# One graph-attention layer on one core: VectorE's order of work in a slot with a projection

## The chip, the cores and the metric

The kernel runs on one core of one Trainium2 chip. The metric is device time in microseconds (us), measured over the whole launch. A core has TensorE (PE; PEld is its weight load), VectorE (DVE), ScalarE (ACT), GpSimd (POOL) and SyncE (SP), which run their own instruction streams and meet at semaphores. TensorE writes its results to PSUM banks, of which there are eight.

## The reference

`x` is 8192 x 128, `adj` 8192 x 8192 with zeros and ones. With batch statistics over the rows:

```
Hn   = (x - mean) * rsqrt(var + 1e-5) * gamma + beta
Hx   = Hn @ Wt + bt
e    = sigmoid(Hx @ Hx.T)
Am   = where(ceil(adj * 0.01) > 0, e, -9e15);  diagonal = 1.0
Aw   = softmax(Am, axis=1)
out1 = leaky_relu(Hn @ W1 + b1)
out2 = leaky_relu(Aw @ (Hn @ W2 + b2))
out  = layernorm(x + concat(out1, out2))
```

## The kernel before, in words

The 8192 rows are 16 groups of 512 (`NG`), each of 4 blocks of 128. Since `e` is symmetric, a tile of scores for a pair of groups (i, j) serves rows i and rows j. The pairs stand in `VISITS`: first (0, 0), then for each j the pairs (0, j) and (j, j), so that new groups come in one by one, and then all the others. A visit is two units (`UT`) of half a tile, 128 x 1024, and the main loops of TensorE, ScalarE and VectorE go over slots k, one unit each, 272 in all. In the text "diagonal" units are those of a pair (j, j), "off" units the others.

What a unit u needs, with the names of the code: TensorE's `make_scores` (L608 to L612; three matmuls for each half, since Hx is held as an fp16 upper and lower part, and a small one at L611 in a diagonal unit), made three slots ahead (`LAG`); ScalarE's `tanh` (L352, one for each half) and `expo` (L357), which together give the weight exp(sigmoid); VectorE's `split` (L442), which makes the fp16 remainder in place, taken one slot ahead; TensorE's `transpose_adj` (L629), 8 transposes of the adjacency tile into `adj_t`; VectorE's first mask `mask_i` (L449), which multiplies weights and transposed adjacency into `p_i`; TensorE's `product_i` (L635 to L637, 24 matmuls). An off unit also has VectorE's second mask `mask_j` (L460) into `p_j`, TensorE's `transpose_p` (L664), ScalarE's `copy_out` (L366) and TensorE's `product_j`. `flush_row` and `flush_column` (L475, L483, L486) move finished sums out of PSUM.

Groups 2 to 15 are projected inside the loops, one every four slots: `projected(k)` is k // 4 + 2 where k is a multiple of four. TensorE issues `project_hx` (L587) and `project_g` (L595) at the end of slot k. In slot k + 1 ScalarE makes the upper part of Hx (`upper_hx`, L337), which waits for both, and at the slot's end, behind tanh and exp of unit k + 1 + 3, the upper part of g (`upper_g`, L342). VectorE makes the lower part of Hx (`lower_hx`, L417), which waits for ScalarE's upper one; adds the biases (`bias_g`, L428), which waits for `project_g`; and makes the lower part of g (`lower_g`, L435), which waits for `upper_g`. With k = 4m the slot k + 1 is the second unit of a diagonal visit, so it has no `mask_j`, and slot k + 2 begins a new off visit.

The projections share three PSUM banks with the scores, in the order of `sc_order`: the scores of unit k + 3, then Hx, then g, then the scores of k + 4. A bank is free once it has been read: the second half of the scores of unit k + 4 waits for `lower_hx` (`lo_made`), the first half of unit k + 5 for `bias_g` (`og_made`).

TensorE's order in a slot k is: `transpose_p(k - 1)`, `make_scores(k + 3)`, `product_j(k - 1)`, `transpose_adj(k + 1)`, `product_i(k)`, projections. `transpose_adj(k + 1)` waits for `mask_i(k)`, because there is one `adj_t`:

```
                if u:
                    pe.wait_ge(masked_i, u)
```

GpSimd computes the first output half of a group from `og` (`first_half`, L245 to L251, after `bias_g`) and sets the diagonal of the adjacency tiles (L258); later it does the layer norm of finished groups. SyncE issues the loads of adjacency (L208, L214) into a ring of three visits; a load waits for the transposes and second masks that read the ring's slot before.

Of the kernel before, what the change touches and what calls it, by code (L numbers as in the profile page):

```python
# [23 lines left out]
def gnn_kernel(nc, x, adj, gamma, beta, Wt, bt, W1, b1, W2, b2, out):  # L24
# [36 lines left out]
    def is_off(u):  # L61
        return 0 <= u < U and VISITS[u // UT][0] != VISITS[u // UT][1]
# [12 lines left out]
    def projected(k):  # L75

        i = k // 4 + 2
        return i if k >= 0 and k % 4 == 0 and i < NG else None

    ctx = ExitStack()  # L80
    with ctx:
# [307 lines left out]
        def _(dve):  # L389
# [25 lines left out]
            def lower_hx(i):  # L415
                dve.wait_ge(hi_made, i + 1)
                stt(out=hx[:, (2 * i + 1) * GW:(2 * i + 2) * GW], in0=hx_bank[i][:, :], scalar=bts,  # L417
                    in1=hx[:, 2 * i * GW:(2 * i + 1) * GW], op0=ALU.add, op1=ALU.subtract).then_inc(lo_made, 1)

            def bias_g(i):  # L420

                dve.wait_ge(og_ready, i + 1)
                if i:
                    dve.wait_ge(out1_made, i)
                    dve.wait_ge(ghi_made, i)
                    dve.wait_ge(glo_made, i)
                bias = b12[:, :].rearrange("p (o n) -> p o n", o=1).to_broadcast([P, GB, 2 * DH])
                tt(og[:, :, :], g_bank[i][:, :].rearrange("p (b n) -> p b n", b=GB), bias, ALU.add  # L428
                   ).then_inc(og_made, 1)

            def lower_g(i):
                dve.wait_ge(og_made, i + 1)
                dve.wait_ge(ghi_made, i + 1)
                b = slice(i * GB, (i + 1) * GB)
                stt(out=g[:, b, DH + 1:GC], in0=og[:, :, DH:2 * DH], scalar=GS, in1=g[:, b, 0:DH],  # L435
                    op0=ALU.mult, op1=ALU.subtract).then_inc(glo_made, 1)

            def split(u):

                dve.wait_ge(exp_done, u + 1)  # L440
                f = f_b[:, u % NF, :]
                tt(f.bitcast(F16)[:, 0::2], f, f.bitcast(BF16)[:, 1::2], ALU.subtract).then_inc(split_done, 1)  # L442

            def mask_i(u):
                dve.wait_ge(split_done, u + 1)
                dve.wait_ge(adjt_ready, u + 1)
                if u >= 2:
                    dve.wait_ge(prod_i_done, u - 1)
                stt(out=p_i[:, u % 2, :], in0=adj_t[:, :], scalar=0.0, in1=f_b[:, u % NF, :],  # L449
                    op0=ALU.is_gt, op1=ALU.mult).then_inc(masked_i, 1)  # L450

            def mask_j(u):
                o = OFF[u]
                v, t = divmod(u, UT)
                if t == 0:
                    dve.wait_ge(adj_loaded[v % RING][1], 16 * loads_of(v, 1))
                if o >= 2:
                    dve.wait_ge(pt_ready, 2 * (o - 1))
                blk = ring[:, v % RING, 1, 2 * t:2 * t + 2, :].rearrange("p b n -> p (b n)")
                stt(out=p_j[:, o % 2, :], in0=blk, scalar=0.0, in1=f_b[:, u % NF, :],  # L460
                    op0=ALU.is_gt, op1=ALU.mult).then_inc(masked_j, 1)
# [7 lines left out]
            def flush_row(i, u):  # L469
                dve.wait_ge(prod_i_done, u + 1)  # L470
                if i == 0:
                    nc.vector.tensor_copy(group(i), sums(acc_i)).then_inc(flushed, 1)
                    return
                dve.wait_ge(flushed, flush_no[("i", i)])
                tt(group(i), sums(acc_i), group(i), ALU.add).then_inc(flushed, 1)  # L475

            def flush_column(v, u):
                i, j = VISITS[v]
                dve.wait_ge(prod_j_done, OFF[UT * v + UT])
                if i == 0:  # L480

                    dve.wait_ge(prod_i_done, u + 1)
                    nc.vector.tensor_copy(group(j), sums(acc_j)).then_inc(flushed, 1)  # L483
                    return
                dve.wait_ge(flushed, flush_no[("j", v)])
                tt(group(j), sums(acc_j), group(j), ALU.add).then_inc(flushed, 1)  # L486
# [5 lines left out]
            split(0)  # L492
            for k in range(U + 1):
                i = projected(k - 1)
                if i is not None:
                    lower_hx(i)
                if k + 1 < U:
                    split(k + 1)
                if i is not None:
                    bias_g(i)  # L500
                if k - 1 in ROW_END:
                    flush_row(ROW_END[k - 1], k - 1)
                if k < U:
                    mask_i(k)
                if is_off(k):
                    mask_j(k)
                if k == 0:
                    bias_g(1)
                    lower_g(1)
                if i is not None:  # L510
                    lower_g(i)
                if k - 1 in COL_END:
                    flush_column(COL_END[k - 1], k - 1)
# [212 lines left out]
```

## Time and profile before

| | us |
|---|---|
| median of 3 runs (lowest, highest) | 1224.55 (1224.0, 1225.17) |
| the profiled execution | 1224.49 |
| its span, first to last instruction | 1222.7 |
| TensorE matmul busy in it | 1142.3 (93%) |
| VectorE busy | 1051.6 (86%) |
| ScalarE busy | 920.8 (75%) |
| GpSimd busy | 457.7 (37%) |

The mean granted TensorE clock is 0.973 of full speed. A timeline row has start, duration, engine, line, operation and operands, and in brackets the idle time before it with what ended it. Ends of matmuls are modelled, and the next item starts a little ahead of the modelled end of the one before.

### The profile page before, as it was taken

Reading aid. Unit: us, or ns where it says so; the run is one execution under the profiler, and the core shown is the slowest. Engines: PE = TensorE matmul, PEld = TensorE weight load, DVE = VectorE, ACT = ScalarE, POOL = GpSimd, SP = SyncE. Lnnn points to the kernel's source line nnn. Section 1 sums busy time; section 2 is a strip of 40 time slices with the busy share of each in tenths; the row PEclk is TensorE's granted clock in tenths of the full one; section 3 lists DMA queues with packets and bytes.
Section 4 is the critical chain, followed back from the end, with each engine's and each line's share of the span. In section 5 each row is a group of like instructions: output and inputs, shape, how many; then the busy total and the mean of one; then the engine's idle time right before and its main releaser. Section 6 shows DMA issues by size and latency. Waiting matters only on the chain.

```text
span 1222.7 us, 42039 instructions
## 1 busy us (share of the span) xinstructions
PE 1142.3 (93%) x18308; PEld 919.1 (75%) x18308; DVE 1051.6 (86%) x1035; ACT 920.8 (75%) x1345; POOL 457.7 (37%) x495
## 2 busy tenths in 40 slices
PE   5878787878899999999999999999999999999993
PEld 4556565656688888888888888888888888888882
DVE  4767767676999999999999999999999999999996
ACT  3657565656788888888888888888888888888881
POOL 1422323232280018005303504506226172666896
PEclk8899898989999999999999999999999999999997
DMA  9354545454698888888888888888888888888861
GB/s 281 104 173 139 173 141 171 142 171 142 227 286 263 256 256 267 261 249 267 261 254 258 268 259 249 277 250 254 270 251 270 253 271 255 261 266 257 268 195 36
DMA packets 147416, 279.74 MB, mean 229 GB/s; under 512 B 5472, under 2 KB 15328, under 8 KB 147232
## 3 DMA queue, kind: packets, MB, share of 16 engines
q1 hardware_dynamic: 145040, 273.43, 73.2%
q8 instruction: 145, 2.38, 0.7%
q0 software_dynamic: 1040, 3.41, 0.7%
q10 hardware_dynamic: 1152, 0.20, 0.1%
q14 instruction: 39, 0.32, 0.1%
HBM read 272.83 MB, written 4.19 MB: 227 GB/s over the span
## 4 chain that ended last, share of the span: by engine, by line
PE 72%; DVE 1%; issue 0%; POOL 0%; ACTq 0%; ACT 0%; DVEq 0%
PE pt_ps L664 16%; PE adj_t L629 8%; PE sc L612 8%; PE sc L609 8%; PE sc L608 8%; PE acc_j L636 4%; PE acc_i L636 4%; PE acc_j L637 4%; PE acc_j L635 4%; PE acc_i L637 4%; PE acc_i L635 4%; DVE res L550 0%; DVE f_b L539 0%; DVE p_i L449 0%; POOL f_b L317 0%
## 5 line engine op out<-in xcount | busy, mean ns | idle before, releaser
L442 DVE TENSOR_TENSOR f_b<-f_b 128x1024 f16<-128x1024 f32 x272 | 389.1, 1430 | 1.6 <-ACT f_b L357 1.6
L352 ACT ACTIVATE f_b<-sc 128x512 f32<-128x512 f32 x544 | 324.9, 598 | 82.3 <-PE sc L612 67.7
L366 ACT COPY p_t<-pt_ps 128x512 f32<-128x512 f32 x480 | 257.9, 589 | 143.4 <-PE pt_ps L664 143.2
L449 DVE SCALAR_TENSOR_TENSOR p_i<-adj_t,f_b 128x1024 f32<-128x1024 bf16 x272 | 330.4, 1215 | 1.8 <-DVE f_b L442 1.7
L357 ACT ACTIVATE f_b<-f_b,cols 128x1024 f32<-128x1024 f32 x272 | 313.7, 1153 | 8.9
L460 DVE SCALAR_TENSOR_TENSOR p_j<-ring,f_b 128x1024 f32<-128x1024 f32 x240 | 299.1, 1246 | 0.0
L664 PE MATMUL pt_ps<-ident_f,p_j 128*128 128x128 f32 x1920 | 256.6, 277 | 0.0
L608 PE MATMUL sc<-xt 128*128 128x512 f16 x544 | 211.3, 388 | 13.6 <-DVE xt L417 12.8
L609 PE MATMUL sc<-xt 128*128 128x512 f16 x544 | 211.2, 388 | 0.0
L612 PE MATMUL sc<-xt 128*128 128x512 f16 x544 | 210.6, 387 | 0.0
L664 PEld LDWEIGHTS pt_ps<-ident_f,p_j 128*128 128x128 f32 x1920 | 206.0, 141 | 0.2
L636 PE MATMUL acc_i<-g,p_i 128*128 128x64 f16 x1936 | 204.2, 195 | 0.0
L635 PE MATMUL acc_j<-g,p_t 128*128 128x65 f16 x1920 | 201.3, 193 | 2.9 <-ACT p_t L366 2.9
L635 PE MATMUL acc_i<-g,p_i 128*128 128x65 f16 x1936 | 203.7, 193 | 0.0
L637 PE MATMUL acc_i<-g,p_i 128*128 128x65 f16 x1936 | 203.1, 193 | 0.0
L635 PEld LDWEIGHTS acc_j<-g,p_t 128*128 128x128 bf16 x1920 | 179.2, 97 | 31.7 <-ACT p_t L366 3.9
L636 PE MATMUL acc_j<-g,p_t 128*128 128x64 f16 x1920 | 201.7, 195 | 0.0
L637 PE MATMUL acc_j<-g,p_t 128*128 128x65 f16 x1920 | 200.6, 192 | 0.0
L636 PEld LDWEIGHTS acc_j<-g,p_t 128*128 128x128 bf16 x1920 | 178.3, 97 | 27.8
L629 PE MATMUL adj_t<-ident_bf,ring 128*128 128x128 bf16 x2176 | 169.2, 222 | 32.2 <-DVE p_i L449 32.1
L288 POOL TENSOR_TENSOR rden<-acc_s,minus_one 128x4 f32<-128x4 f32 x13 | 14.8, 1136 | 492.5 <-DVE acc_s L475 480.1
L635 PEld LDWEIGHTS acc_i<-g,p_i 128*128 128x128 bf16 x1936 | 181.1, 97 | 0.0
(105 smaller groups left out, 1679.2 us busy)
## 6 DMA issues: line engine op xcount, KB each, us to landing
ring<-in_adj_dram SPq DMA_DIRECT2D x256, 1024.0 KB, 5.5
res<-in_x_dram SPq DMA_DIRECT2D x8, 512.0 KB, 7.5
out_dram<-res POOLq DMA_DIRECT2D x13, 256.0 KB, 3.9
out_dram<-res SPq DMA_DIRECT2D x1, 768.0 KB, 4.1
wt<-in_L_gnn_Wt_dram ACTq DMA_DIRECT2D x1, 64.0 KB, 6.3
w<-in_L_gnn_W_dram ACTq DMA_DIRECT2D x2, 32.0 KB, 6.4
b<-in_L_gnn_b_dram ACTq DMA_DIRECT2D x2, 32.0 KB, 6.0
cols<-in_L_gnn_gamma_dram ACTq DMA_DIRECT2D x1, 0.5 KB, 2.9
```

The source lines that it names most:

```text
L352: nc.scalar.activation(f_b[:, u % NF, h * GW:(h + 1) * GW], sc[sc_no[("s", u, h)] % NSC][:, :], ACT.Tanh, scale=0.5 / (HS * HS)).then_inc( ...
L357: nc.scalar.activation(f_b[:, u % NF, :], f_b[:, u % NF, :], ACT.Exp, scale=0.5, bias=exp_bias).then_inc(exp_done, 1)
L442: tt(f.bitcast(F16)[:, 0::2], f, f.bitcast(BF16)[:, 1::2], ALU.subtract).then_inc(split_done, 1)
L449: stt(out=p_i[:, u % 2, :], in0=adj_t[:, :], scalar=0.0, in1=f_b[:, u % NF, :], op0=ALU.is_gt, op1=ALU.mult).then_inc(masked_i, 1)
L460: stt(out=p_j[:, o % 2, :], in0=blk, scalar=0.0, in1=f_b[:, u % NF, :], op0=ALU.is_gt, op1=ALU.mult).then_inc(masked_j, 1)
L608: mm(o[:, :], j_hi, hx[:, hi:hi + GW], start=True, stop=False)
L609: mm(o[:, :], j_hi, hx[:, lo:lo + GW], start=False, stop=False)
L612: mm(o[:, :], j_lo, hx[:, hi:hi + GW], start=False, stop=True).then_inc(scores_ready, 1)
L635: mm(acc[:, col:col + AC], hi, g[:, gblk, 0:AC], start=first, stop=False, skip_group_check=True)
L636: mm(acc[:, col:col + DH], hi, g[:, gblk, AC:GC], start=False, stop=False, skip_group_check=True)
L637: return mm(acc[:, col:col + AC], lo, g[:, gblk, 0:AC], start=False, stop=True, skip_group_check=True)
L664: m = nc.tensor.transpose(pt_ps[h][:, b * P:(b + 1) * P], p_j[:, o % 2, c:c + P], ident_f[:, :])
```

## The change

In VectorE's loop the lower half of Hx and the biases of a projected group move behind the split of the next unit, the row flush and the first mask. `lower_g` and everything on the other engines stay where they are.

```
             split(0)
             for k in range(U + 1):
                 i = projected(k - 1)
-                if i is not None:
-                    lower_hx(i)
                 if k + 1 < U:
                     split(k + 1)
-                if i is not None:
-                    bias_g(i)
                 if k - 1 in ROW_END:
                     flush_row(ROW_END[k - 1], k - 1)
                 if k < U:
                     mask_i(k)
+                if i is not None:
+                    lower_hx(i)
+                    bias_g(i)
                 if is_off(k):
                     mask_j(k)
```

## Rows read from the trace of the kernel before

**Rows 1.** The page: the span, and TensorE's busy tenths in 40 slices

```profile
span 1222.7 us, 42039 instructions
...
PE   5878787878899999999999999999999999999993
```

**Rows 2.** Windows: busy us of each engine (instructions), granted clock, DMA share, GB/s

```profile
core 0: us, PE busy (x) PEld busy (x) DVE busy (x) ACT busy (x) POOL busy (x), PEclk, DMA share, GB/s
85.59:104.86 19.27, 15.93 (x230) 11.87 (x230) 14.21 (x15) 12.50 (x19) 5.55 (x8) 1.00 0.51 165
185.44:205.73 20.29, 17.20 (x230) 12.66 (x230) 14.21 (x15) 12.39 (x19) 5.24 (x8) 0.92 0.50 156
105.00:305.00 200.00, 169.45 (x2287) 125.79 (x2288) 141.94 (x140) 123.40 (x179) 52.40 (x80) 0.91 0.49 156
189.90:193.30 3.40, 3.40 (x33) 2.02 (x30) 3.40 (x3) 0.60 (x1) 2.42 (x3) 0.50 0.05 20
```

**Rows 3.** The line of `lower_hx`: its instructions and VectorE's idle time before them

```profile
L417 DVE SCALAR_TENSOR_TENSOR xt<-sc,cols,xt x14: 750/751/751, 43.9 to 307.4; 128x512 f16<-128x512 f32 x14
...
  ACT xt L337: 81.7, 16
```

**Rows 4.** Timeline of VectorE, two starts of `lower_hx` and one repeat

```profile
85.59 0.75 DVE L417 SCALAR_TENSOR_TENSOR xt<-sc,cols,xt 128x512 f16<-128x512 f32 x1 [5.92 <-ACT xt L337]
...
104.86 0.75 DVE L417 SCALAR_TENSOR_TENSOR xt<-sc,cols,xt 128x512 f16<-128x512 f32 x1 [4.87 <-ACT xt L337]
...
185.44 0.75 DVE L417 SCALAR_TENSOR_TENSOR xt<-sc,cols,xt 128x512 f16<-128x512 f32 x1 [5.88 <-ACT xt L337]
186.11 1.34 DVE L442 TENSOR_TENSOR f_b<-f_b 128x1024 f16<-128x1024 f32 x1
187.34 0.68 DVE L428 TENSOR_TENSOR og<-sc,b 128x512 f32<-128x512 f32 x1
...
189.36 0.47 DVE L435 SCALAR_TENSOR_TENSOR g<-og,g 128x256 f16<-128x256 f32 x1 [0.21 <-ACT g L342]
189.75 1.38 DVE L442 TENSOR_TENSOR f_b<-f_b 128x1024 f16<-128x1024 f32 x1
191.01 1.22 DVE L449 SCALAR_TENSOR_TENSOR p_i<-adj_t,f_b 128x1024 f32<-128x1024 bf16 x1
192.13 1.43 DVE L460 SCALAR_TENSOR_TENSOR p_j<-ring,f_b 128x1024 f32<-128x1024 f32 x1
...
196.22 1.22 DVE L460 SCALAR_TENSOR_TENSOR p_j<-ring,f_b 128x1024 f32<-128x1024 f32 x1
```

**Rows 5.** Timeline of TensorE in the same repeat

```profile
181.46 0.61 PE L629 MATMUL adj_t<-ident_bf,ring 128*128 128x128 bf16 x8
...
186.25 0.39 PE L608 MATMUL sc<-xt 128*128 128x512 f16 x1 [0.91 <-DVE xt L417]
...
189.29 0.27 PE L629 MATMUL adj_t<-ident_bf,ring 128*128 128x128 bf16 x2 [2.17 <-DVE p_i L449]
...
193.26 0.41 PE L612 MATMUL sc<-xt 128*128 128x512 f16 x1
193.50 0.27 PE L629 MATMUL adj_t<-ident_bf,ring 128*128 128x128 bf16 x2
```

**Rows 6.** Timeline of TensorE in the repeat from 85.59, and behind the last `lower_hx`

```profile
89.45 0.22 PE L629 MATMUL adj_t<-ident_bf,ring 128*128 128x128 bf16 x1 [2.18 <-DVE p_i L449]
...
90.63 0.38 PE L608 MATMUL sc<-xt 128*128 128x512 f16 x1
...
92.45 0.23 PE L629 MATMUL adj_t<-ident_bf,ring 128*128 128x128 bf16 x1 [0.24 <-DVE p_i L449]
...
314.25 0.23 PE L629 MATMUL adj_t<-ident_bf,ring 128*128 128x128 bf16 x1 [0.23 <-DVE p_i L449]
```

**Rows 7.** Timeline of ScalarE: exp of the unit, and the upper part of g

```profile
187.79 1.15 ACT L357 ACTIVATE f_b<-f_b,cols 128x1024 f32<-128x1024 f32 x1
188.85 0.41 ACT L342 ACTIVATE g<-og 128x256 f16<-128x256 f32 x1
```

**Rows 8.** Timeline of GpSimd: the last leaky instruction of the group

```profile
191.75 0.73 POOL L251 TENSOR_TENSOR res<-res,leak 128x256 f32<-128x256 f32 x1
```

More of the change, by code:

```diff
@@ L494, in _ @@
                 i = projected(k - 1)
-                if i is not None:
-                    lower_hx(i)
                 if k + 1 < U:
                     split(k + 1)
-                if i is not None:
-                    bias_g(i)
                 if k - 1 in ROW_END:
@@ L504, in _ @@
                     mask_i(k)
+                if i is not None:
+                    lower_hx(i)
+                    bias_g(i)
                 if is_off(k):
```

## The prediction

> **What bounds the kernel now.** I read the split of the span by stages first, then the moved instructions' own line, then the timelines of the engines over one repeat of the pattern. The span is 1222.7 us, and TensorE's slices read 7 to 9 tenths for its first quarter and 9 behind it [rows 1]. The first part is the stage with projections, where TensorE is busy 84% of the time (169.45 of the 200 us from 105) [rows 2]; the edit touches only that. There, 14 of the second instruction `lower_hx` start between 43.9 and 307.4 us [rows 3], one every four slots, so a repeat takes (307.4 - 43.9) / 13 = 20.27 us. Whatever a repeat loses or gains is carried to the end, since TensorE is the bound behind.
>
> VectorE sits idle ahead of each `lower_hx`: 81.7 us over 16 of them [rows 3], 5.88 us in the repeat shown, which starts at T = 185.44 [rows 4]. That looks like a gain for whoever puts work there, so the question is who waits for that work. In the repeat at T = 185.44 TensorE waits twice: 0.91 us for `lower_hx` before the second half of the scores at 186.25, and 2.17 us for the first mask before the adjacency transposes at 189.29 [rows 5]. It then goes without a rest to the next `lower_hx`. Here the third thing must be read, the granted clock. It is 0.50, the lower of its two levels (1.2 GHz), from 189.90 to 193.30 [rows 2], right behind the second wait. The repeat from 85.59 to 104.86 has the same 2.18 us wait but no fall: clock 1.00, and 19.27 us long, against 20.29 at clock 0.92 [rows 2, 4, 6]. Over the ten repeats from 105 to 305 us the clock is 0.91: 0.09 x 2 x 200 = 36 us at half rate, which is ten or eleven stretches of 3.4 us, one in each repeat [rows 2].
>
> In the repeat without the fall one more wait shows: at 92.45 TensorE waits 0.24 us for the *second* slot's mask [rows 6]. So even with a full clock, TensorE would run into VectorE again 6.86 us after `lower_hx` starts (92.45 - 85.59). That point decides the case.
>
> **The change, part by part.** Call the slot with the projection the slot after it was issued, k = 4m + 1, and T the start of its `lower_hx`. No DMA and no instruction is added or taken away; five VectorE instructions change places. The flush of a row does not fall in such a slot, and neither does a second mask (the slot's unit is a diagonal one).
>
> *Split and first mask go early.* VectorE is free from 185.44 - 5.88 = 179.56 [rows 4]. The split (1.34 us) fits at once. The mask needs the adjacency transposes of 181.46 to 182.07 [rows 5] and then runs 1.22 us, to about 183.3, 2.1 us before T. Both are hidden under TensorE's products and projections. `lower_hx` still waits for ScalarE and starts at T unchanged: cost nothing, and if that cover were gone the price would be up to 1.34 + 1.22 us a repeat.
>
> *TensorE's second wait goes.* With the mask ready, the transposes follow the second half of the scores, which ends 1.68 us after T (189.29 - 2.17 - 185.44) [rows 5]; the next item starts some 0.16 us ahead of a modelled end (193.50 against 193.26 + 0.41) [rows 5]. So transposes start at T + 1.5, the next scores 1.18 us later (90.63 - 89.45), and these end 1.58 us on (92.45 - 0.24 - 90.63) [rows 6], at T + 4.3. These transposes start 2.3 us sooner than now. What is late next?
>
> *The second slot's split and mask do not move.* They stand behind `lower_g`, and `lower_g` waits for ScalarE's upper part of g. ScalarE does that after tanh and exp of the unit whose second score half waited for `lower_hx`: exp at 187.79, upper part at 188.85, done 189.26 [rows 7]; `lower_g` at 189.36, split at 189.75, mask at 191.01, done 192.23 = T + 6.79 [rows 4]. None of it depends on what was moved; `bias_g` ends 1.25 us earlier (it no longer stands behind the split) and VectorE then idles about 2.5 us for ScalarE. So TensorE, ready at T + 4.3, restarts at T + 6.86 as in the repeat without a fall. Its 2.17 us wait is swapped for one of about 2.6 us, one slot later, and at full clock the repeat is 19.27 us either way: the gain of the move is zero there. The earlier `bias_g` also frees a score bank and starts GpSimd's leaky chain earlier; neither is waited for.
>
> *The second mask of that slot* took 1.43 us at 192.13 where the next took 1.22 at 196.22 [rows 4]; GpSimd's last leaky instruction ran from 191.75 to 192.48 [rows 8], and would now be over before. VectorE's 1.43 us ends at T + 8.1 where TensorE would want it at 6.86 + 1.18 = T + 8.0: worth 0 to 0.1 us a repeat. The Trainium skill (Advanced Engine Details and Errata, Mode Summary) says that GpSimd and two-port VectorE instructions block each other; by that rule the 0.2 us would not vanish but could fall on the split, which then lies beside GpSimd, and the repeat would stay at 19.27 us. I take 19.2 us.
>
> *The clock.* What the fall costs: from 189.29 to 193.50 TensorE did in 4.21 us what took 92.45 - 0.24 - 0.16 - 89.45 = 2.60 without it: 1.6 us for each low stretch [rows 5, 6]. The Trainium skill (TensorE: Matmul & The Clock Gate, Terms) puts the penalty at the throttled time by one minus the ratio; that would be 3.4 x 0.5 = 1.7 us, and the sum below some 1 us higher. Now only 20.29 - 19.27 = 1.0 of the 1.6 us counts, since the low stretch covers the slot where TensorE would have waited for VectorE at T + 6.86 anyway (0.4 us at the mask, 0.2 at the pair behind it). After the change the long wait ends *at* T + 6.86, and a fall that follows it lies wholly on TensorE's unbroken work to the next `lower_hx`: 19.2 + 1.6 = 20.75 us at most. If the low stretch begins while TensorE still waits, up to some 0.8 us of it is idle time and costs nothing, 20.35. Before, low stretches began within a microsecond of the wait's end (0.6 at 189.90); I take the middle, 20.55 us.
>
> *Sum.* The waits of 2.2 us were followed by a fall in each of the ten repeats from 105 us, but not in the one at 85.59 or behind the last `lower_hx` [rows 2, 6]; one of 2.6 us should be no kinder. Thirteen repeats: 12 x 20.55 + 1 x 19.2 = 265.8 us against 263.5, +2.3. The stretch behind the last `lower_hx` had no fall before (314.25 - 307.4 = 6.83 us, with the 0.23 us wait for the mask) [rows 6]; after it will likely have one, +1.3. Together +3.6 us. The profiled execution took 1224.49 us outside a span of 1222.7, and stands 0.06 us under the median of 1224.55, so the forecast is 1228.1 us.
>
> **Rivals.** A. *The clock stays up.* The remaining waits, 0.91 and 2.6 us, now stand apart with 3.5 us of work between, where before 0.9 us of work separated them; if it was the pair that brought the fall, it goes. Against it: the stretch from 186 to 190 has the long wait in it, and the new one is longer. Then 13 x 19.2 = 249.6, 13.9 us less: 1210.6 us. If half of the repeats keep the clock, 1219. Chance 0.17 together.
> B. *Slower still*, by one mechanism: every low stretch starts behind the restart at T + 6.86, so each costs its full 1.6 us. 13 x 20.75 = 269.8, +6.3, and +1.5 for the last: 1232. It decides where the low stretch starts against T + 6.86. Chance 0.08.
> C. *No change.* The falls that are added and those avoided cancel, with two or three repeats of 19.2 us among 14 and the rest near 20.4: 1222 to 1227. Chance 0.22.
> D. *The wait simply goes*, because the VectorE queue catches up by itself: 14 x 2.17 = 30 us, 1194. Against it: `lower_g` starts 0.1 us after ScalarE's part is done, so it does wait for it [rows 4, 7]. Chance 0.03, and that the mask isn't ready before T, so that the edit does nothing or worse, is inside C: the transposes it needs ended 3.4 us ahead of T.
> Main case: 1227 to 1231, chance 0.5.
>
> **Numbers.** About 0.2% (2.4 us) is what a measurement of this kernel can tell from none. Slower by more: main case and B, 0.58. Within: C, 0.22. Faster by more: A and D, 0.2. The range leaves out D, most of A's far end and half of B: 1217 to 1231.5 us.
>
> **What would show it.** In the profile after: split and mask ahead of `lower_hx`, the idle time before it cut from 5.9 to some 2.1 us; a new VectorE idle of about 2.5 us before `lower_g`, released by ScalarE's upper part of g; TensorE's wait for a mask still there, 2.6 us, but before the transposes of the next slot, ending 6.8 to 6.9 us after each `lower_hx` begins; repeats of 20.4 to 20.75 us with a clock of about 0.92 and one or two of 19.2 at 1.00. The forecast is wrong if the clock in 60 to 320 us rises to near 1.00 (A), if `lower_g` starts well before T + 3.9 (D), or if `lower_hx` itself starts later against the projection.

## The result and the profile after

The changed kernel takes 1244.13 us (median of 4 runs, 1243.57 to 1246.06) against 1224.28 before: 1.0164 times as long, 95% interval 1.0146 to 1.0181. The forecast was 1228.1 us with a range of 1217 to 1231.5: the direction was right, the size was missed by 16 us, and the time lies outside the range. Each ratio here and below is to the kernel before as measured in the same set; three executions of the later sets (1484, 2946 and 3518 us) were in a slow state and are left out of the ratios.

The page of the changed kernel, its span and TensorE's slices. As in [rows 1] TensorE's digit is 9 from the twelfth slice on, but a slice is now 31.0 us instead of 30.6:

```profile
span 1241.8 us, 42039 instructions
...
PE   5778878787899999999999999999999999999993
```

The windows view of it (same columns as [rows 2]): one repeat of each kind, counted from one start of `lower_hx` to the next, a stretch inside the second, and the middle of the stage:

```profile
194.83:216.04 21.21, 17.20 (x230) 13.17 (x230) 14.79 (x14) 12.47 (x19) 5.58 (x8) 0.92 0.49 150
172.36:194.83 22.47, 18.45 (x230) 13.85 (x230) 14.75 (x15) 12.47 (x19) 4.44 (x8) 0.85 0.44 142
179.00:185.70 6.70, 5.95 (x45) 4.60 (x46) 6.70 (x7) 1.70 (x3) 0.00 (x0) 0.50 0.52 158
120.00:320.00 200.00, 163.81 (x2152) 125.08 (x2151) 136.84 (x130) 116.02 (x168) 42.11 (x76) 0.90 0.46 145
```

A repeat is now about 21.2 us, or 22.3 to 22.5 us in four of thirteen; before most were near 20.29, or 19.27 without a fall of the clock [rows 2]. In the longer kind the low clock lasts 6.8 us instead of 3.4, as the third row shows. VectorE is busy 14.79 us a repeat against 14.21 for the same instructions. The new places, on the line of `lower_hx` (answers to [rows 3]) and on VectorE's timeline (to [rows 4]):

```profile
L417 DVE SCALAR_TENSOR_TENSOR xt<-sc,cols,xt x14: 749/750/774, 44.4 to 324.5; 128x512 f16<-128x512 f32 x14
...
  ACT xt L337: 31.3, 15
```

```profile
191.55 1.22 DVE L449 SCALAR_TENSOR_TENSOR p_i<-adj_t,f_b 128x1024 f32<-128x1024 bf16 x1 [1.62 <-issue]
194.83 0.75 DVE L417 SCALAR_TENSOR_TENSOR xt<-sc,cols,xt 128x512 f16<-128x512 f32 x1 [2.06 <-ACT xt L337]
195.50 0.68 DVE L428 TENSOR_TENSOR og<-sc,b 128x512 f32<-128x512 f32 x1
198.75 0.50 DVE L435 SCALAR_TENSOR_TENSOR g<-og,g 128x256 f16<-128x256 f32 x1 [2.57 <-ACT g L342]
199.17 1.87 DVE L442 TENSOR_TENSOR f_b<-f_b 128x1024 f16<-128x1024 f32 x1
200.94 1.21 DVE L449 SCALAR_TENSOR_TENSOR p_i<-adj_t,f_b 128x1024 f32<-128x1024 bf16 x1
202.07 1.21 DVE L460 SCALAR_TENSOR_TENSOR p_j<-ring,f_b 128x1024 f32<-128x1024 f32 x1
```

("issue" means that the profile shows nothing that ended the idle time.) The edit did what it says. Split and first mask are done before `lower_hx`, whose idle time fell from 5.9 to 2.06 us. Behind it VectorE now idles 2.57 us at `lower_g`, released by ScalarE's upper part of g, and `lower_g` starts 3.92 us after `lower_hx`, exactly as before (189.36 - 185.44 [rows 4]). The new thing is the next row: the split takes 1.87 us where it took 1.38. So TensorE restarts half a microsecond later than in any repeat without a fall before, 7.4 us after `lower_hx` instead of 6.86 [rows 6], after a wait of 3.1 us (TensorE's timeline):

```profile
202.21 0.62 PE L628 MATMUL adj_t<-ident_bf,ring 128*128 128x128 bf16 x8 [3.10 <-DVE p_i L449]
```

And GpSimd's timeline, for [rows 8]:

```profile
198.24 0.73 POOL L249 TENSOR_TENSOR res<-res,leak 128x256 f32<-128x256 f32 x1
199.05 0.79 POOL L251 TENSOR_TENSOR res<-res,leak 128x256 f32<-128x256 f32 x1
```

GpSimd's chain starts 1.2 us sooner after `lower_hx`, since `bias_g` does. Its second addition is under way when the split starts. Before, the split was under way when GpSimd's first addition started, and GpSimd's instruction was the long one:

```profile
190.09 1.59 POOL L249 TENSOR_TENSOR res<-res,leak 128x256 f32<-128x256 f32 x1
```

That row is of the kernel before, and so is the split of 1.38 us beside it [rows 4].

**The bill.** Thirteen repeats took 324.53 - 44.38 = 280.15 us against 263.5. A repeat with the stretched split but at full clock takes 19.64 us (measured below, with matmuls in the wait), thirteen of them 255.3. A low stretch of 3.4 us adds 21.21 - 19.64 = 1.57 us, thirteen times 20.4. The second half of the long low stretches adds 22.47 - 21.21 = 1.26, four times 5.0. Together 280.7. The stretch behind the last `lower_hx` lost 2 us more, and the first one started 0.45 us later, which makes up the 19.1 us between the two spans.

### The profile page after: what moved, and what is told of

The parts are those of the page before. It is cut to its first block, busy times and chain, and to the rows that moved or that the text cites. A ratio compares the mean times of both kernels' runs of the same rounds, so it can differ in the third digit from the quotient of the medians.

```text
span 1241.8 us, 42039 instructions
## 1 busy us (share of the span) xinstructions
PE 1148.7 (93%) x18308; PEld 930.3 (75%) x18308; DVE 1058.3 (85%) x1035; ACT 920.4 (74%) x1345; POOL 450.2 (36%) x495
## 4 chain that ended last, share of the span: by engine, by line
PE 71%; DVE 1%; issue 0%; POOL 0%; ACTq 0%; ACT 0%; DVEq 0%
PE pt_ps L663 15%; PE adj_t L628 8%; PE sc L607 7%; PE sc L608 7%; PE sc L611 7%; PE acc_j L635 4%; PE acc_i L635 4%; PE acc_j L636 4%; PE acc_j L634 4%; PE acc_i L636 4%; PE acc_i L634 4%; DVE res L549 0%; DVE f_b L538 0%; DVE p_i L449 0%; POOL f_b L317 0%
## 5 line engine op out<-in xcount | busy, mean ns | idle before, releaser
L442 DVE TENSOR_TENSOR f_b<-f_b 128x1024 f16<-128x1024 f32 x272 | 395.8, 1455 | 1.6 <-ACT f_b L357 1.6
L460 DVE SCALAR_TENSOR_TENSOR p_j<-ring,f_b 128x1024 f32<-128x1024 f32 x240 | 295.8, 1232 | 0.0
L663 PE MATMUL pt_ps<-ident_f,p_j 128*128 128x128 f32 x1920 | 267.0, 284 | 0.0
L607 PE MATMUL sc<-xt 128*128 128x512 f16 x544 | 209.6, 385 | 14.5 <-DVE xt L417 13.6
L663 PEld LDWEIGHTS pt_ps<-ident_f,p_j 128*128 128x128 f32 x1920 | 215.3, 145 | 0.0
L635 PE MATMUL acc_i<-g,p_i 128*128 128x64 f16 x1936 | 210.8, 198 | 0.0
L634 PE MATMUL acc_i<-g,p_i 128*128 128x65 f16 x1936 | 210.3, 196 | 0.0
L636 PE MATMUL acc_i<-g,p_i 128*128 128x65 f16 x1936 | 209.8, 195 | 0.0
L608 PE MATMUL sc<-xt 128*128 128x512 f16 x544 | 208.5, 383 | 0.0
L611 PE MATMUL sc<-xt 128*128 128x512 f16 x544 | 207.3, 381 | 0.0
L634 PEld LDWEIGHTS acc_i<-g,p_i 128*128 128x128 bf16 x1936 | 184.8, 99 | 0.0
```

Source lines behind the costliest of these rows:

```text
L607: mm(o[:, :], j_hi, hx[:, hi:hi + GW], start=True, stop=False)
L608: mm(o[:, :], j_hi, hx[:, lo:lo + GW], start=False, stop=False)
L611: mm(o[:, :], j_lo, hx[:, hi:hi + GW], start=False, stop=True).then_inc(scores_ready, 1)
L634: mm(acc[:, col:col + AC], hi, g[:, gblk, 0:AC], start=first, stop=False, skip_group_check=True)
L635: mm(acc[:, col:col + DH], hi, g[:, gblk, AC:GC], start=False, stop=False, skip_group_check=True)
L636: return mm(acc[:, col:col + AC], lo, g[:, gblk, 0:AC], start=False, stop=True, skip_group_check=True)
```

## The experiments

Two theories stood after the result. One: VectorE blocked at `lower_g` keeps the wait alive, GpSimd's additions stretch the split behind it, and the clock's fall behind the wait costs most. The rivals: ScalarE's tanh, which now also runs beside that split, stretches it; the clock is a by-product; the block at `lower_g` is harmless, as VectorE's own work keeps the slots apart.

**GpSimd's chain later.** In the changed kernel:

```
                 pool.wait_ge(og_made, i + 1)
+                if i >= 2:
+                    pool.wait_ge(masked_i, 4 * (i - 2) + 3)
```

> The changed kernel, but GpSimd starts its leaky chain of a group only after the first mask of the second slot, so that it no longer runs beside the split behind lower_g. Theory 1 (GpSimd's additions L249 and L251 hold up that split, 1.88 us against 1.38 before): the split goes back to 1.38 us, TensorE restarts 6.9 us after lower_hx instead of 7.4, each of 14 repeats is 0.5 us shorter, so 1244.1 - 7 = 1237 us, down to 1232 if the long low stretches of the clock (6.8 us) get fewer too. Rival (ScalarE's tanh, which since the change runs beside the same split, holds it up): the split stays at 1.88 us and the time at 1244 us.

Measured 1228.74 us, 1.0043 (1.0028 to 1.0058). VectorE's timeline, then GpSimd's (lines stand two higher for the added code):

```profile
172.29 1.35 DVE L444 TENSOR_TENSOR f_b<-f_b 128x1024 f16<-128x1024 f32 x1
...
176.08 1.42 DVE L444 TENSOR_TENSOR f_b<-f_b 128x1024 f16<-128x1024 f32 x1
...
178.47 1.60 DVE L462 SCALAR_TENSOR_TENSOR p_j<-ring,f_b 128x1024 f32<-128x1024 f32 x1
179.99 1.93 DVE L444 TENSOR_TENSOR f_b<-f_b 128x1024 f16<-128x1024 f32 x1
```

```profile
174.89 1.92 POOL L247 TENSOR_SCALAR leak<-og 128x256 f32<-128x256 f32 x1 [12.62 <-issue]
...
178.26 0.73 POOL L251 TENSOR_TENSOR res<-res,leak 128x256 f32<-128x256 f32 x1
179.06 1.60 POOL L253 TENSOR_TENSOR res<-res,leak 128x256 f32<-128x256 f32 x1
```

The split behind `lower_g` is back at 1.35 us with ScalarE's order untouched, and the stretch went where GpSimd went: a later split takes 1.93 us beside the same addition. ScalarE's tanh still runs beside the first one, 171.75 to 172.95 (ScalarE's timeline):

```profile
171.75 1.20 ACT L354 ACTIVATE f_b<-sc 128x512 f32<-128x512 f32 x2
```

So it is GpSimd, not ScalarE. `lower_hx` of this slot started at 168.04; TensorE's wait is 2.5 us and ends 6.75 us behind that:

```profile
174.80 0.39 PE L630 MATMUL adj_t<-ident_bf,ring 128*128 128x128 bf16 x2 [2.48 <-DVE p_i L451]
```

The repeats are alike, 20.46 to 20.50 us, each with one low stretch of 3.4 us; none is long. The half microsecond was thus worth 15 us and not the 7 to 12 expected. With the full-clock repeats of the next two experiments the sum is 13 x 0.6 = 7.8 us for the split itself (19.64 against 19.04), 5.0 for the long halves that are gone, and 1.7 because a low stretch costs 20.48 - 19.04 = 1.44 us here against 1.57. In the changed kernel the long low stretches began 6.3 to 6.6 us after `lower_hx`, 0.8 us or more ahead of TensorE's restart at 7.4. Here the low stretches begin at 6.6 too, but TensorE restarts at 6.75. That this is why none is long was not tried by itself.

**Matmuls in the wait, after and before.** In the changed kernel, 12 of them ahead of the transposes of the slot behind:

```
+                if projected(k - 2) is not None:
+                    for _ in range(12):
+                        mm(pt_ps[0][:, :], hx[:, 0:P], hx[:, 0:GW], start=True, stop=True)
                 if k + 1 < U:
                     transpose_adj(k + 1)
```

> The changed kernel, with 12 matmuls of 512 columns (2.6 us at full clock) into a free PSUM bank, whose result nobody reads, ahead of the adjacency transposes of the second slot, where TensorE waits 3.1 us for the mask. Theory 1 (most of the loss is the fall of the granted clock behind that wait, 1.45 us in a repeat with a low stretch of 3.4 us and 1.3 more with one of 6.8): the clock stays near 1.00, TensorE still restarts at 7.4 us after lower_hx, repeats of 19.8 us, about 1244.1 - 14 x 1.45 - 5 = 1219 us. Rival (the loss is VectorE's order and its contention with GpSimd, the clock is a by-product): the time stays within 3 us of 1244, or rises by what the 12 matmuls add.

In the kernel before, 10, one slot earlier (`projected(k - 1)`, where its wait is):

> The kernel before, with 10 such matmuls (2.2 us) ahead of the adjacency transposes of the slot with the projection, where TensorE waits 2.2 us for the first mask. Theory 1: the clock stays up, every repeat is like the one of 19.27 us, 13 x 19.27 = 250.5 against 263.5, so about 1211 us. Rival (the fall costs nothing in the kernel before, since VectorE is the bound at 6.86 us): 1224 us, or more by what the matmuls add.

Measured 1217.60 us, 0.9951 (0.9935 to 0.9968), and 1211.15 us, 0.9899 (0.9884 to 0.9914). A repeat of the first, and in the second fence one of the second (windows view):

```profile
162.79:182.43 19.64, 18.20 (x242) 12.97 (x242) 14.68 (x14) 12.38 (x19) 4.49 (x8) 1.00 0.50 162
```

```profile
159.40:178.67 19.27, 18.09 (x240) 12.81 (x240) 14.22 (x15) 12.51 (x19) 5.53 (x8) 1.00 0.52 169
```

Both agree with theory 1, to 1.4 and 0.2 us. TensorE does more work and the kernels are 26.5 and 13 us faster, at a clock of 1.00 in the whole stage. The changed kernel was 19.9 us slower than the one before; with the matmuls in both, 6.5 us of that are left. So the clock was the largest term of the loss, 13.4 us, and not a by-product. The Trainium skill (TensorE: Matmul & The Clock Gate, Terms) reckons the penalty as throttled time by one minus the ratio; an estimate by it is 1.7 us for a stretch of 3.4. The repeats here show 1.0 us of it on the path before (20.29 - 19.27), where part lies beside waits, and 1.57 after (21.21 - 19.64). What is left between the two at full clock, 19.64 against 19.27, is the stretched split less what the changed order gains (next experiment).

**Both cures together** in the changed kernel:

> The changed kernel with both cures: GpSimd's leaky chain later, and 12 matmuls in TensorE's wait. Theory 1 (the stretched split and the clock are the whole loss, and they add up): the second transposes start 6.75 us after lower_hx, clock 1.00, repeats of 19.0 to 19.1 us, 1217.6 - 14 x 0.6 = 1209 us. Rival (the two overlap, or GpSimd's later chain now stretches a split on TensorE's path): repeats of 19.5 us or more, 1215 us or above.

Measured 1209.49 us, 0.9880 (0.9863 to 0.9898), the repeat 19.04 us at clock 1.00:

```profile
139.71:158.75 19.04, 18.12 (x242) 13.00 (x242) 14.82 (x15) 12.39 (x19) 7.36 (x8) 1.00 0.56 166
```

The terms add up: the stretched split costs 19.64 - 19.04 = 0.6 us a repeat. With both gone the changed order is worth 0.2 us a repeat over the old one: that is all that moving split and mask brings while `lower_g` stays where it is.

**Half of the change**, the split alone ahead (split, `lower_hx`, `bias_g`, first mask):

```
-                if i is not None:
-                    lower_hx(i)
                 if k + 1 < U:
                     split(k + 1)
                 if i is not None:
+                    lower_hx(i)
                     bias_g(i)
```

> Half of the change: VectorE's order is split, lower_hx, bias_g, first mask. Theory 1 (bias_g is earlier by the length of the split, so GpSimd's additions come beside the split behind lower_g and stretch it to 1.9 us as in the changed kernel; TensorE's first wait is cut from 2.2 to 0.9 us, and a second of some 2 us comes behind it): the split behind lower_g takes 1.85 to 1.9 us, the second transposes start at 7.4 us, repeats of 19.8 us plus up to 1.45 for a low stretch, 1224 to 1238 us, not under the kernel before. Rival (half of the move avoids the harm, since no wait is long any more and the clock stays up, and the stretch of the split needs the whole move): repeats of 19.3 us, 1211 us.

Measured 1227.51 us, 1.0026 (1.0015 to 1.0038). The timeline of VectorE:

```profile
170.54 0.51 DVE L435 SCALAR_TENSOR_TENSOR g<-og,g 128x256 f16<-128x256 f32 x1 [1.43 <-ACT g L342]
170.98 1.85 DVE L442 TENSOR_TENSOR f_b<-f_b 128x1024 f16<-128x1024 f32 x1
```

`lower_hx` of this slot started at 166.63, so `lower_g` again starts 3.91 us behind it. TensorE waits 0.94 us at the first mask and 1.98 at the second. The stretched split is there with only the split moved, because it is the earlier `bias_g` that starts GpSimd sooner. Repeats are of 19.6 or 21.2 us (windows view, three in a row):

```profile
147.04:166.63 19.59, 17.39 (x230) 12.58 (x230) 14.56 (x14) 12.50 (x19) 4.57 (x8) 0.91 0.52 162
166.63:187.83 21.20, 17.36 (x230) 13.39 (x230) 14.65 (x15) 12.60 (x19) 5.54 (x8) 0.92 0.47 151
187.83:207.41 19.58, 15.76 (x230) 11.79 (x230) 14.55 (x15) 12.50 (x19) 4.44 (x8) 1.00 0.50 160
```

The second has its low stretch behind the restart at 7.4 us and pays 1.6 us for it. The third has none. The first has one too, but it begins 3.3 us after `lower_hx`, is over before the restart, and costs nothing: it is not the fall that costs but its place against the restart, as rival B had it.

**`lower_g` later.** In the changed kernel, behind the masks of the next slot:

```
-                if i is not None:
-                    lower_g(i)
+                if projected(k - 2) is not None:
+                    lower_g(projected(k - 2))
```

> The changed kernel, with lower_g moved one slot on, behind that slot's two masks. Theory 1 (the change gains nothing because VectorE stands blocked at lower_g for 2.6 us while the next split and mask wait behind it): VectorE goes straight on to the split and mask, TensorE has no wait but the 0.9 us for lower_hx, the clock stays up, repeats of 16.5 to 17.2 us, about 1224.3 - 45 = 1179 us. Rival (the transposes, scores or VectorE's own work hold the slots apart, so the wait moves once more): repeats of 18 us or more, 1195 us or above.

Measured 1181.15 us, 0.9654 (0.9640 to 0.9668). VectorE's timeline, `lower_hx` of the slot starting at 113.29:

```profile
113.96 0.68 DVE L428 TENSOR_TENSOR og<-sc,b 128x512 f32<-128x512 f32 x1
114.55 1.39 DVE L442 TENSOR_TENSOR f_b<-f_b 128x1024 f16<-128x1024 f32 x1
115.82 1.22 DVE L449 SCALAR_TENSOR_TENSOR p_i<-adj_t,f_b 128x1024 f32<-128x1024 bf16 x1
116.95 1.33 DVE L460 SCALAR_TENSOR_TENSOR p_j<-ring,f_b 128x1024 f32<-128x1024 f32 x1
118.20 0.96 DVE L435 SCALAR_TENSOR_TENSOR g<-og,g 128x256 f16<-128x256 f32 x1
```

No idle time: split and mask follow at once, the mask is ready 3.75 us after `lower_hx`, and TensorE takes it at 4.1. Repeats are 17.0 us at clock 1.00. The block was what kept the wait alive. One other wait is left, which theory 1 had not foreseen: the next mask comes 0.5 us late, behind `lower_g` (0.96 us beside GpSimd) and another stretched split of 1.55. So `lower_g` was moved on to the slot whose projection comes next (`projected(k - 4)`):

> The changed kernel, with lower_g three slots later, at the end of the slot whose projection comes next, where VectorE stands idle before the next lower_hx. With lower_g one slot later the split behind it took 1.56 us and TensorE met the mask at 8.9 us, 0.65 us later than its own work needs. Theory 1 (lower_g's 0.47 us, and the stretched split behind it, are what is left on the path there): repeats of 16.4 to 16.6 us, about 1181.2 - 13 x 0.5 = 1174 us. Rival (GpSimd stretches the next VectorE instruction instead, so the mask is as late): repeats stay at 17.0 us, 1181 us.

Measured **1171.13 us**, 0.9567 (0.9552 to 0.9582), the fastest of all and 3 us under what theory 1 expected. A repeat of it:

```profile
109.87:126.20 16.33, 15.42 (x230) 11.87 (x230) 14.28 (x14) 12.25 (x19) 6.82 (x8) 1.00 0.61 198
```

and who waits on TensorE in the whole kernel (the chain of waits of that engine, us in total, times, longest):

```profile
PE sc L607 <- DVE xt L417: 13.6, 14, 1.8
...
PE adj_t L628 <- DVE p_i L449: 1.2, 1, 1.2
```

TensorE waits for no mask any more, except once. What is left in each repeat is the 0.9 us for `lower_hx`.

**Is it the later `lower_g` alone?** The same two places in VectorE's *old* order:

> The kernel before (VectorE's old order), with lower_g one slot later, behind that slot's two masks. It asks whether the later lower_g is a gain by itself or only together with the change. Theory 1 (in the old order TensorE's wait is for the first mask, 3.85 us after lower_hx starts, and a low stretch of the clock follows it; lower_g blocks only 0.2 us): that wait and the low stretches stay, repeats with one stay at 20.2 to 20.3 us, so 1221 to 1224 us. Rival (lower_g costs by itself, with its 0.47 us and its wait on the path in every slot): 0.4 to 0.7 us for each of 14 repeats, 1214 to 1218 us.

> VectorE's old order with lower_g three slots later, the fourth corner beside the kernel before, the changed kernel and the fastest one. Theory 1 (the late lower_g is worth its 50 us only with the changed order, because in the old order TensorE's wait for the first mask, with the low stretch of the clock behind it, sets the restart): repeats of 20.2 us with a low stretch, 1219 to 1224 us. Rival (the late lower_g does the work alone, and the changed order adds little): 1180 us or less.

Measured 1224.94 us, 1.0005 (0.9996 to 1.0015), and 1224.12 us, 0.9997 (0.9987 to 1.0007): no difference, with most repeats at 20.1 to 20.4 us (the expectations' upper end, 1224 us, was passed by 0.9 and 0.1). TensorE's wait of 2.17 us for the first mask stands in them as before:

```profile
188.15 0.22 PE L629 MATMUL adj_t<-ident_bf,ring 128*128 128x128 bf16 x1 [2.17 <-DVE p_i L449]
```

That row is of the second. The two rivals fail: the late `lower_g` alone brings nothing. The six versions side by side, in us:

| `lower_g` | old order | changed order |
|---|---|---|
| same slot | 1224.28 | 1244.13 |
| one slot later | 1224.94 | 1181.15 |
| three slots later | 1224.12 | 1171.13 |

Each edit alone brings nothing or harm, and the two together 53 us. There are two waits in a row: for the first mask, which the change removes, and for the second slot's mask, which the late `lower_g` removes. With either one left, TensorE stands still for 2 us or more, and the clock falls behind that wait in most repeats.

## Why the prediction was wrong in size

- *Split and first mask early, at no cost; `lower_hx` unmoved; TensorE's wait exchanged for one a slot later because `lower_g` blocks VectorE.* Right, to the place: TensorE waits for the second slot's mask, and `lower_g` starts at T + 3.92. The experiment with `lower_g` one slot later shows that the block is the cause of that wait.
- *"TensorE, ready at T + 4.3, restarts at T + 6.86."* **This is the step that failed.** It restarted at T + 7.4, since the split behind `lower_g` took 1.87 us. "None of it depends on what was moved" was false: `bias_g` was moved, GpSimd's chain starts behind it and came 1.2 us sooner, and its second addition held up the split. The paragraph on the second mask saw the chain come sooner. It quoted the rule that would have pointed there (the Trainium skill, Advanced Engine Details and Errata, Mode Summary: GpSimd and two-port VectorE instructions block each other; the rows here show the split held up beside an addition, 1.87 us against 1.38, and no run shows whether the split counts as two-port). But it priced the effect with the 0.2 us that the mask had lost, not with the 0.86 us that GpSimd's own addition had lost beside the split (1.59 against 0.73 us). The row of 1.59 stood in GpSimd's timeline of the kernel before and was not used. With that half microsecond alone removed the time is 1228.74 us, and the repeats are 20.48 us where the forecast had 20.55. That closeness is in part luck: the full-clock repeat was put at 19.2 and measured 19.04, the fall at 1.35 and measured 1.44.
- *The clock.* That a fall would follow the moved wait and lie on TensorE's path was right, and rival A (the clock stays up) did not come: a low stretch came with each of the fourteen waits. Two sizes were off. A low stretch of 3.4 us cost 1.57 us in the changed kernel, near the forecast's upper end of 1.6, not the middle of 1.35; "within a microsecond of the wait's end" was read from one repeat, and in the kernel before low stretches began from 1.3 us ahead of it (46.5 against 47.8) to 1.4 us behind it (292.3 against 290.9). And low stretches were held to be 3.4 us each, yet the first repeat of the kernel before, with 21.34 us, had a longer one (windows view of before; 0.16 x 2 x 21.34 = 6.8 us):

```profile
43.92:65.26 21.34, 18.19 (x230) 13.50 (x230) 14.18 (x13) 12.50 (x19) 7.42 (x13) 0.84 0.47 153
```

  The changed kernel has four of them, 5 us in all. Of the 16 us missed, the stretched split is thus 7.8 and the long low stretches 5.0, and the rest lies in the size and number of the ordinary falls and outside the thirteen repeats; this is an accounting from the rows, no test of each part.
- *Rival B* (1232 us) named the right mechanism, how much of a low stretch lies behind the restart, and the range ended there. Its condition held in five of the thirteen repeats; in the other eight the low stretch began 0.1 to 1.0 us ahead of the restart. It had no room for a longer wait, because no bound was put on the restart itself.
- *The second mask* lost its 0.2 us as forecast (1.21 us). At full clock and without the stretched split the changed order gains 0.2 us a repeat, 19.04 against 19.27, where the forecast had 0 to 0.1; TensorE's restart, 0.1 us earlier than in the old order (6.77 against 6.86), may be the other part.

## What to carry to other kernels

Moving an instruction forward in an in-order queue helps only if what then stands at the head of the queue isn't blocked; look for the next instruction that waits for another engine, and move that one back, before counting a gain. When a move shifts the start of another engine's chain, look at which of the two engines' instructions was stretched beside which: the order of arrival decides who pays, and the stretch can land on the critical one. A wait of TensorE can cost half as much again in granted clock (here 1.0 us for one of 2.17, 1.6 for one of 3.1); a version with idle matmuls in the wait measures that part by itself.

## What the runs showed of the hardware

Where VectorE's 128x1024 split and one of GpSimd's 128x256 additions meet, the one that starts later is held up. The split took 1.3 to 1.45 us alone or when it started first (the addition then took 1.59 instead of 0.73), and mostly 1.53 to 1.93 us when an addition was already running, the more the more of the addition was left. It is not so for every instruction of GpSimd: with the one-input L247 already running, and 0.7 us of it left, the split of 176.08 in the first experiment took 1.42 us.

A longer wait of TensorE costs more than its length: 0.6 us less of it (3.10 to 2.48) shortened a repeat by 0.7 us, and by 2.0 us where a low stretch of 6.8 us (granted clock 0.50) became one of 3.4. The fall costs by its place: a low stretch that was over before TensorE's restart cost nothing (19.59 us against 19.58 without one). Why four of the thirteen repeats had the long kind was not tried by itself; the rows show only that they began 0.8 us or more ahead of the restart. And 12 matmuls whose results nobody reads made the changed kernel 26.5 us faster.
